# The expert lookup: similarity products between pick groups, two early applications, and five small operations moved from VectorE to ScalarE and GpSimd

## The chip, the cores and the metric

The kernel runs on one core of a Trainium2 chip. The core has engines that run side by side and meet at semaphores: TensorE (PE, matrix products; PEld is its weight load), VectorE (DVE), ScalarE (ACT), GpSimd (POOL) and SyncE (SP), the last mostly for DMAs. The metric is the device time of one execution in microseconds, lower is better; it is given as the median of several runs. A separate execution is recorded by the hardware profiler.

## The reference

Input is x (1 x 4096 x 256). Layer 0 is a layer norm, a linear "agent" attention and eight routed experts; layer 1 is a layer norm, a 16-head causal attention with ALiBi bias, and a lookup of experts by product keys, whose SiLU gates the attention's output. The change lies in that lookup:

```python
q = (xn @ wq.T).reshape(B, N, 2, HEADS, DIM_KEY).transpose(2, 0, 1, 3, 4)
sim = jnp.einsum('pbnhd,hkpd->pbnhk', q, keys)
sx, ix = jax.lax.top_k(sim[0], TOPK)            # 16 of 64, 8 heads, 2 sides
sy, iy = jax.lax.top_k(sim[1], TOPK)
all_scores = (sx[..., :, None] + sy[..., None, :]).reshape(B, N, HEADS, TOPK * TOPK)
scores, pk = jax.lax.top_k(all_scores, TOPK)    # 16 of the 256 pairs
indices = jnp.take_along_axis(all_indices, pk, axis=-1)
h = jnp.einsum('bnd,bnhkd->bnhk', xn, table_down[indices])
h = jax.nn.gelu(h, approximate=False) * jax.nn.softmax(scores, axis=-1)
out = jnp.einsum('bnhk,bnhkd->bnd', h, table_up[indices])
x = x + s * silu(out)                           # s: the attention's output
```

## The kernel before, in words

`lookup_experts` handles 32 tiles of 128 rows in a software pipeline. Step i finds the keys of tile i, spreads the choice of tile i-1, multiplies and sums tile i-2, and combines tile i-3 with the residual. Steps 3 to 30 are a loop (`Fori`), the rest is written out; each engine has its own hand-written order (`step` in each engine's block), and semaphores tie them together. The tables of the used 4096 experts stay in SBUF; instead of a gather, products with all of them are formed and one-hot matrices pick.

TensorE, in the order of its queue: the `ps_down` products of tile i-2 with the down table (L1579, 64 products, 128 passes in the trace); 16 products that sum the decoded column offset into `ps_turn` (L1586); a transpose of the softmax weights (L1590); the similarity products `ps_sims` of tile i+1 (`sims`, L1557, 4 products, 8 passes); after `high` the row and column numbers (L1596, L1598) and the weights' lower part (L1601, L1602), which together are called the turn here; two pick groups; 16 products `ps_turn` from `past` (L1610), called the offsets; six more pick groups; the `ps_up` products (L1620, 32 products, 64 passes). A pick group g (`pick`, L1567) multiplies the one-hots A and B of 16 tokens into one of two PSUM banks; it waits until group g-2 has been read.

VectorE: `find` (from L1718) takes the 16 best of 64 similarities per head and side in two rounds of MAX8, MAX_INDEX and MATCH_REPLACE, forms the 50 possible sums (`cand`, L1744), takes the 16 best of these in two rounds (`best`, `pos`), and decodes the place into row and column: `past` (L1774), a product with `m.steps` (L1780), `off16` (L1783), `past` again, a second product (L1788). Between these stand the eight applications (`fill`, `apply`, L1797: G times the picked weights, one for each pick group). `weigh` (from L1697) makes the softmax weights, and `spread_out` (from L1800) builds B (L1805 to L1809) and A (L1811). Five small operations stand between: the gate product (`apply_gate`, L1821), the key conversion (L1740), `rise` (L1748), the residual sum (`add_residual`, L1825) and the scores below the best, `e` (L1770). `Chain` (`ch`) orders VectorE behind its own results: `link` waits at once, `start` and `wait` allow work between.

ScalarE: eight GELUs (L1646), `whT` (L1650), the widening of `rise` to `m.steps` (L1653), four widening copies `rowX`, `colX`, `whX`, `wlX` (L1658 to L1662; `c_tc` counts the last), the copy of the next similarities (`copy_sims`, L1638), the exponential of `e` (L1667) and the SiLU gate (L1671). GpSimd only issues the output DMA (L1682). SyncE loads the transposed rows of the next tiles and the two residual tiles (L1528 to L1540).

Of the kernel before, what the change touches and what calls it, by code (L numbers as in the profile page):

```python
# [11 lines left out]
P = 128  # L12
# [1270 lines left out]
PH = 8  # L1283
# [155 lines left out]
def lookup_experts(nc, mem, d, m):  # L1439
# [36 lines left out]
    c_rise = Count(mem, "rises_given", 1, 1)  # L1476
# [9 lines left out]
    c_turn = Count(mem, "choice_transposed", 1)  # L1486
    c_tc = Count(mem, "choice_copied", 1, 1)
# [35 lines left out]
    with nc.Block() as block:  # L1523
# [23 lines left out]
        def _(pe):  # L1547
# [4 lines left out]
            def sims(i):  # L1552
                wait(pe, c_xs, i, 16)
                wait(pe, c_S, i - 1, 1)
                for h in range(2):
                    for c in range(CC):
                        last = mm(ps_s[:, h * 512:(h + 1) * 512], xs[:, c, :], m.wk[:, c, h * 512:(h + 1) * 512],  # L1557
                                  start=(c == 0), stop=(c == CC - 1))
                last.then_inc(c_sims.sem, 1)
# [11 lines left out]
            def step(i, peeled):  # L1571
# [10 lines left out]
                if spread:  # L1582
                    wait(pe, c_dec, i - 1, 1)
                    wait(pe, c_tc, i - 2, 1)
# [6 lines left out]
                if ahead:  # L1591
                    sims(i + 1)
# [10 lines left out]
                if finish:  # L1603
                    wait(pe, c_ab, i - 2, 1)
                    pick(i - 2, 0, 2)
                if keys:
                    wait(pe, c_past, i, 1)
                    wait(pe, c_tc, i - 1, 1)
# [4 lines left out]
                if finish:  # L1613
                    pick(i - 2, 2, NP)
# [8 lines left out]
            sims(0)  # L1623
# [6 lines left out]
        def _(act):  # L1630
            act.sem_inc(c_g.sem, c_g.credit)
            act.sem_inc(c_oc.sem, 1)
            act.sem_inc(c_tc.sem, 1)

# [5 lines left out]
            def step(i, peeled):  # L1640
# [10 lines left out]
                if keys:  # L1651
                    wait(act, c_rise, i, 1)
# [24 lines left out]
        def _(pool):  # L1677
            def step(i, peeled):
                keys, spread, finish, ahead, close = stages(i, peeled)
                if close:  # L1680
                    wait(pool, c_fin, i - 3, 2)
                    pool.dma_start(out_t[:, bass.ds(i - 3, 1), :], x1[:, :]).then_inc(c_k.sem, 16)  # L1682

            run(pool, step)

        @block.vector
        def _(vec):
# [4 lines left out]
            vec.sem_inc(c_rise.sem, 1)  # L1692
# [331 lines left out]
```

## Time and profile before

| | us |
|---|---|
| median of 3 runs (4230.04 to 4233.5) | 4233.48 |
| the profiled execution | 4247.95 |
| its span | 4246.3 |
| VectorE busy in the span | 3295.5 (78%) |
| TensorE busy | 3734.1 (88%) |
| ScalarE busy | 2047.2 (48%) |
| GpSimd busy | 102.4 (2%) |

The span runs from the first to the last instruction of the profiled execution, whose own time is 1.65 us longer. That execution took 14.5 us more than the median of the runs. The share of busy time is an average over all stages; the lookup begins near 2530 us. Rows are written: engine, line of the code, operation, what it writes and reads, how many; in square brackets the idle time of the engine ahead of it and what ended it.

### The profile page before, as it was taken

The page shows a single profiled execution, that of the slowest core. Times are in us where ns is not written, and L with a number is a line of the kernel's source. Part 1 is how long each engine was busy: PE and PEld are TensorE (multiplying, and loading weights), DVE is VectorE, ACT ScalarE, POOL GpSimd, SP SyncE. Part 2 cuts the span into 40 slices and gives each one's busy share as a digit, 9 for nine tenths or more (in the row PEclk, how much of TensorE's full clock was granted, in tenths as well). Part 3 has the DMA queues.
Part 4 walks back from the last instruction along what each step waited for, and adds up shares of the span by engine and source line. Part 5 has one row for each costly group of instructions (what it writes and reads, how often), then busy time and mean ns, then how long its engine had stood idle before and what let it go on. Part 6 is the DMA issues. An engine that isn't in the chain of part 4 may idle for free. (4 is left out here: it accounts for less than half of the span.)

```text
span 4246.3 us, 91745 instructions
## 1 busy us (share of the span) xinstructions
PE 3734.1 (88%) x36173; PEld 2446.2 (58%) x36173; DVE 3295.5 (78%) x10883; ACT 2047.2 (48%) x2306; POOL 102.4 (2%) x140
## 2 busy tenths in 40 slices
PE   5899718999999999999999984888888888888889
PEld 4688615334333333333333344877778877778778
DVE  4122364888888888888888529999999999999994
ACT  2011122377877787878787723333333333333331
POOL 0200110000000000000000000000000000000000
PEclk8799859699999999999999976899989999988889
DMA  2477643101010101010100030000000000000000
GB/s 105 172 296 294 220 156 107 49 1 18 1 18 1 18 1 18 1 18 1 18 1 1 1 129 7 13 12 12 12 12 12 12 12 12 12 14 16 14 10 11
DMA packets 94896, 196.00 MB, mean 46 GB/s; under 512 B 15976, under 2 KB 75664, under 8 KB 81552
## 3 DMA queue, kind: packets, MB, share of 16 engines
q1 hardware_dynamic: 84016, 166.63, 12.5%
q0 software_dynamic: 4608, 12.59, 0.9%
q10 hardware_dynamic: 6048, 13.63, 0.9%
q8 instruction: 160, 2.62, 0.3%
q14 instruction: 64, 0.52, 0.0%
HBM read 152.97 MB, written 39.85 MB: 45 GB/s over the span
## 5 line engine op out<-in xcount | busy, mean ns | idle before, releaser
L1085 DVE TENSOR_REDUCE mxc<-sq 128x1 f32<-128x512 f32 (+3 forms) x2304 | 1397.8, 642 | 241.9 <-PE sq L1140 141.7
L1007 ACT ACTIVATE pT<-st,abias_pair 128x1024 f32<-128x1024 f32 (+1 forms) x1152 | 1224.0, 1067 | 355.1 <-PE st L1158 211.7
L1140 PE MATMUL sq<-ka,qa 54*128 54x512 f16 (+3 forms) x2304 | 827.3, 377 | 28.6 <-DVE mxc L1085 19.0
L1158 PE MATMUL st<-qa,ka 54*128 54x512 f16 (+1 forms) x2304 | 787.8, 379 | 19.1 <-ACT pT L1007 18.1
L1185 PE MATMUL o<-pT,vpair 128*32 128x256 f32 x8704 | 709.3, 398 | 3.3 <-ACT o_sb L1023 2.8
L1158 PEld LDWEIGHTS st<-qa,ka 54*128 54x128 f16 x2304 | 202.4, 93 | 587.5 <-issue 459.7
L1620 PE MATMUL ps_up<-arena,G 128*128 128x256 f32 x2048 | 478.3, 397 | 25.1 <-DVE G L1797 25.1
L1579 PE MATMUL ps_down<-xh_t,arena 128*128 128x128 f32 x4096 | 472.8, 277 | 5.3 <-ACT G L1646 5.3
L1579 PEld LDWEIGHTS ps_down<-xh_t,arena 128*128 128x128 f32 x4096 | 466.8, 193 | 12.7 <-ACT G L1646 11.1
L1620 PEld LDWEIGHTS ps_up<-arena,G 128*128 128x128 f32 x2048 | 407.0, 200 | 86.9 <-DVE G L1797 28.5
L1671 ACT ACT_TABLE_LOAD x32 | 41.1, 1283 | 637.1 <-PE ps_up L1620 637.0
L1185 PEld LDWEIGHTS o<-pT,vpair 128*32 128x32 f32 x8704 | 174.3, 109 | 244.0 <-issue 228.7
L1140 PEld LDWEIGHTS sq<-ka,qa 54*128 54x128 f16 x2304 | 209.0, 93 | 170.6 <-DVE mxc L1085 124.4
L1811 DVE TENSOR_TENSOR A<-rowX,iota 128x4096 f16<-128x4096 f16 x128 | 284.5, 2285 | 0.0
L1567 PE MATMUL ps_pick<-B,A 128*128 128x32 f16 x8192 | 239.9, 184 | 42.5 <-DVE G L1797 42.4
L1646 ACT ACTIVATE G<-ps_down 128x512 f32<-128x512 f32 x256 | 150.3, 597 | 243.6 <-PE ps_down L1579 243.1
L1567 PEld LDWEIGHTS ps_pick<-B,A 128*128 128x128 f16 x8192 | 230.4, 101 | 50.9 <-DVE G L1797 48.9
L1797 DVE TENSOR_TENSOR G<-ps_pick,G 128x512 f32<-128x512 f32 x256 | 173.3, 687 | 33.9 <-PE ps_pick L1567 29.3
L612 ACT ACTIVATE h<-ps_h,tab 128x128 f32<-128x128 f32 x160 | 45.6, 368 | 306.0 <-PE ps_h L540 306.0
L1653 ACT COPY steps<-rise 128x4096 f16<-128x4096 f16 x32 | 115.4, 3605 | 90.4 <-DVE rise L1748 90.4
L540 PEld LDWEIGHTS ps_h<-xe,w 128*128 128x128 f32 x1280 | 152.0, 195 | 4.2 <-DVE xe L578 2.3
L540 PE MATMUL ps_h<-xe,w 128*128 128x128 f32 x1280 | 152.5, 279 | 1.6 <-DVE xe L578 1.6
(251 smaller groups left out, 4367.6 us busy)
## 6 DMA issues: line engine op xcount, KB each, us to landing
w<-in_w SPq DMA_DIRECT2D x80, 1024.0 KB
kq<-halves SPq DMA_DIRECT2D x8, 1024.0 KB, 3.9
ka<-kq SPq DMA_DIRECT2D x48, 128.0 KB
qa<-kq SPq DMA_DIRECT2D x48, 128.0 KB
sorted_x<-blank SPq DMA_DIRECT2D x5, 1024.0 KB, 9.0
xs<-sorted_x SPq DMA_DIRECT2D x40, 128.0 KB
sorted_y<-y ACTq DMA_DIRECT2D x40, 128.0 KB, 1.7
x_rows<-in_x SPq DMA_DIRECT2D x4, 1024.0 KB, 9.1
```

The source lines that it names most:

```text
L540: last = mm(ps_h[b % 2][:, f // 4, (f % 4) * P:(f % 4 + 1) * P], w1[b][:, c, f * P:(f + 1) * P], xe[b % 2][:, c, :], start=(c == 0), stop= ...
L1007: nc.scalar.activation(pT[s % 4][:, :, q0:], st[:, s % 2, :, q0:], ACT.Exp, bias=abias[u][:, hd, kt:kt + 1]).then_inc(c_exp.sem, 1)
L1085: nc.vector.tensor_reduce(mxc[b % 2][:, hd, a, k:k + 1], sq[:, n % 2, 0:w], AXX, ALU.max).then_inc(c_max.sem, 1)
L1140: last = mm(sq[:, n % 2, 0:w], m.qa[uu][used, q:q + P], m.ka[uu][used, k * QB:k * QB + w], start=True, stop=(k < b))
L1158: last = mm(st[:, s % 2, j, q0:], m.ka[u][used, kt * P:(kt + 1) * P], m.qa[u][used, b * QB + q0:(b + 1) * QB], start=True, stop=(r < 0))
L1185: last = mm(o4[r:r + 32, lo:hi], m.vpair[u][:, GK * g + j, hd, :], pT[(s + hd) % 4][:, j, lo:hi], start=(g == 0 and part == 0), stop=(g == ...
L1567: last = mm(ps_p[g % 2][:, j, :], A[:, k, :], B[:, half, k, :], start=(half == 0), stop=(half == 1))
L1579: last = mm(ps_h[g % 2][:, j, :], m.down[:, c, g * HB + j, :], xh[:, c, :], start=(c == 0), stop=(c == CC - 1))
L1620: last = mm(ps_o[:, 0:C], G[:, j, :], m.up[:, j, :], start=(j == 0), stop=(j == JJ - 1))
L1646: nc.scalar.activation(G[:, g * HB:(g + 1) * HB, :], ps_h[g % 2][:, :, :], ACT.Gelu).then_inc(c_g.sem, 1)
L1797: v.tensor_tensor(part, ps_p[g % 2][:, :, :].rearrange("p t j -> p j t"), part, ALU.mult).then_inc(c_w.sem, 1)
L1811: last = v.tensor_tensor(A[:, k:k + P // 4, :].rearrange("p t (g r) -> p t g r", r=RL), rowX[:, k:k + P // 4, :].unsqueeze(2).broadcast_to ...
```

## The change

The five small operations leave VectorE. The key conversion goes to ScalarE (counted by the new `c_key`); `rise`, `e` (counted by the new `c_below`), the gate product and the residual sum go to GpSimd. ScalarE's exponential now stands ahead of `copy_sims`, and a new count `c_tt` is raised after `colX`, so that TensorE's offsets no longer wait for all four copies. Applications 0 and 1 move up into `find`, behind the second round of `best` and behind the last MAX_INDEX; the others move up by one place. TensorE's four similarity products move from ahead of the turn to between the pick groups.

```diff
-            def sims(i):
-                wait(pe, c_xs, i, 16)
-                wait(pe, c_S, i - 1, 1)
-                for h in range(2):
-                    for c in range(CC):
-                        last = mm(ps_s[:, h * 512:(h + 1) * 512], xs[:, c, :], m.wk[:, c, h * 512:(h + 1) * 512],
-                                  start=(c == 0), stop=(c == CC - 1))
-                last.then_inc(c_sims.sem, 1)
+            def sims(i, lo, hi):
+                if lo == 0:
+                    wait(pe, c_xs, i, 16)
+                    wait(pe, c_S, i - 1, 1)
+                for part in range(lo, hi):
+                    h, c = divmod(part, CC)
+                    last = mm(ps_s[:, h * 512:(h + 1) * 512], xs[:, c, :], m.wk[:, c, h * 512:(h + 1) * 512],
+                              start=(c == 0), stop=(c == CC - 1))
+                if hi == 2 * CC:
+                    last.then_inc(c_sims.sem, 1)
...
                 if spread:
                     wait(pe, c_dec, i - 1, 1)
-                    wait(pe, c_tc, i - 2, 1)
+                    wait(pe, c_tt, i - 2, 1)
...
-                if ahead:
-                    sims(i + 1)
...
                 if finish:
                     wait(pe, c_ab, i - 2, 1)
                     pick(i - 2, 0, 2)
+                if ahead:
+                    sims(i + 1, 0, 2)
+                if finish:
+                    pick(i - 2, 2, 3)
+                if ahead:
+                    sims(i + 1, 2, 3)
+                if finish:
+                    pick(i - 2, 3, 4)
                 if keys:
                     wait(pe, c_past, i, 1)
-                    wait(pe, c_tc, i - 1, 1)
+                    wait(pe, c_tt, i - 1, 1)
...
                 if finish:
-                    pick(i - 2, 2, NP)
+                    pick(i - 2, 4, 5)
+                if ahead:
+                    sims(i + 1, 3, 4)
+                if finish:
+                    pick(i - 2, 5, NP)
...
                 if keys:
+                    wait(act, c_val, i, 1)
+                    nc.scalar.copy(key[:, :, 1:, :].rearrange("p s a h -> p s h a"),
+                                   idx[:, :, :].rearrange("p (s h) a -> p s h a", s=2)).then_inc(c_key.sem, 1)
                     wait(act, c_rise, i, 1)
...
-                    nc.scalar.copy(colX[:, :, :], ps_t[:, 1, :].unsqueeze(2).broadcast_to([P, P, JL]))
+                    nc.scalar.copy(colX[:, :, :], ps_t[:, 1, :].unsqueeze(2).broadcast_to([P, P, JL])
+                                   ).then_inc(c_tt.sem, 1)
...
+                if keys:
+                    wait(act, c_below, i, 1)
+                    nc.scalar.activation(e[:, :, :], e[:, :, :], ACT.Exp).then_inc(c_e.sem, 1)
                 if ahead:
                     copy_sims(i + 1)
-                if keys:
-                    wait(act, c_top, i, 1)
-                    nc.scalar.activation(e[:, :, :], e[:, :, :], ACT.Exp).then_inc(c_e.sem, 1)
...
                 if close:
+                    wait(pool, c_oc, i - 3, 1)
+                    wait(pool, c_rows, i - 3, 32)
+                    nc.gpsimd.tensor_tensor(s1[:, :], s1[:, :], gate[:, :], ALU.mult).then_inc(c_fin.sem, 1)
+                    wait(pool, c_fin, i - 3, 1)
+                    nc.gpsimd.tensor_tensor(x1[:, :], x1[:, :], s1[:, :], ALU.add).then_inc(c_fin.sem, 1)
+                if keys:
+                    wait(pool, c_key, i, 1)
+                    nc.gpsimd.tensor_tensor(rise[:, :, :, :], key[:, :, 1:, :], key[:, :, 0:TOP, :],
+                                            ALU.subtract).then_inc(c_rise.sem, 1)
+                if close:
                     wait(pool, c_fin, i - 3, 2)
                     pool.dma_start(out_t[:, bass.ds(i - 3, 1), :], x1[:, :]).then_inc(c_k.sem, 16)
-
+                if keys:
+                    wait(pool, c_top, i, 1)
+                    nc.gpsimd.tensor_tensor(e[:, :, :], best[:, :, :], best[:, :, 0:1].broadcast_to([P, PH, TOP]),
+                                            ALU.subtract).then_inc(c_below.sem, 1)
...
                 vec.sem_inc(c_val.sem, 1)
-                gated()
-                ch.start(v.tensor_copy(key[:, :, 1:, :].rearrange("p s a h -> p s h a"),
-                                       idx[:, :, :].rearrange("p (s h) a -> p s h a", s=2)))
...
                 ch.link(last)
-                v.tensor_tensor(rise[:, :, :, :], key[:, :, 1:, :], key[:, :, 0:TOP, :],
-                                ALU.subtract).then_inc(c_rise.sem, 1)
-                added()
                 split_before()
...
                     last = v.max(out=best[:, h, 8:16], in_=cand[:, h, :])
-                ch.link(last)
+                ch.start(last)
+                fill(0)
+                ch.wait()
...
-                ch.link(last)
-                v.tensor_tensor(e[:, :, :], best[:, :, :], best[:, :, 0:1].broadcast_to([P, PH, TOP]), ALU.subtract)
+                ch.start(last)
+                fill(1)
+                ch.wait()
...
```

Where this moves instructions on VectorE, from the second round of `best` to the second product (the written-out step after the loop; the loop's order is the same). Before:

```order
L1768 MAX_INDEX pos<-best,cand 128x8 x8
L1770 TENSOR_TENSOR e<-best 128x128
L1771 CAST pos<-pos 128x128
L1774 TENSOR_TENSOR past<-pos,first 128x2048
L1797 TENSOR_TENSOR G<-ps_pick,G 128x32x16
L1780 TENSOR_TENSOR prod<-past,steps 128x2048
L1797 TENSOR_TENSOR G<-ps_pick,G 128x32x16
L1783 CAST off<-ps_turn 128x128
L1784 TENSOR_TENSOR past<-off,ranks 128x2048
L1797 TENSOR_TENSOR G<-ps_pick,G 128x32x16
L1788 TENSOR_TENSOR prod<-past,steps 128x2048
L1797 TENSOR_TENSOR G<-ps_pick,G 128x32x16 x2
```

With the change (the line numbers are those of the new file; `G<-ps_pick,G` is an application):

```order
L1792 MAX best<-cand 128x8 x8
L1826 TENSOR_TENSOR G<-ps_pick,G 128x32x16
L1798 MAX_INDEX pos<-best,cand 128x8 x8
L1826 TENSOR_TENSOR G<-ps_pick,G 128x32x16
L1802 CAST pos<-pos 128x128
L1805 TENSOR_TENSOR past<-pos,first 128x2048
L1810 TENSOR_TENSOR prod<-past,steps 128x2048
L1826 TENSOR_TENSOR G<-ps_pick,G 128x32x16
L1813 CAST off<-ps_turn 128x128
L1814 TENSOR_TENSOR past<-off,ranks 128x2048
L1826 TENSOR_TENSOR G<-ps_pick,G 128x32x16
L1818 TENSOR_TENSOR prod<-past,steps 128x2048
```

Two applications stand ahead of `past` instead of behind it, one instead of two between `past` and `off16`, and one instead of two behind the second product.

On TensorE, in the loop, from the similarity products to the last pick group. Before:

```order
L1557 MATMUL ps_sims<-wk,xs_t 128x512 x4
L1596 MATMUL ps_turn<-high,scaled 128x128
L1598 MATMUL ps_turn<-scaled,prod 128x128 x16
L1596 MATMUL ps_turn<-high,scaled 128x128
L1598 MATMUL ps_turn<-scaled,prod 128x128 x16
L1601 MATMUL ps_up<-ident,wgt 128x128
L1602 MATMUL ps_up<-whT,scaled 128x128
L1567 MATMUL ps_pick<-B,A 128x32 x64
L1610 MATMUL ps_turn<-pos,scaled 128x128
L1610 MATMUL ps_turn<-past,scaled 128x128 x15
L1567 MATMUL ps_pick<-B,A 128x32 x192
```

With the change, from the end of the turn (`ps_pick` x32 is one pick group):

```order
L1605 MATMUL ps_up<-whT,scaled 128x128
L1572 MATMUL ps_pick<-B,A 128x32 x64
L1509 ISA
L1561 MATMUL ps_sims<-wk,xs_t 128x512 x2
L1572 MATMUL ps_pick<-B,A 128x32 x32
L1561 MATMUL ps_sims<-wk,xs_t 128x512
L1572 MATMUL ps_pick<-B,A 128x32 x32
L1621 MATMUL ps_turn<-pos,scaled 128x128
L1621 MATMUL ps_turn<-past,scaled 128x128 x15
L1572 MATMUL ps_pick<-B,A 128x32 x32
L1561 MATMUL ps_sims<-wk,xs_t 128x512
L1572 MATMUL ps_pick<-B,A 128x32 x96
```

The four similarity products, ahead of the turn before, now stand two, one and one between pick groups; four pick groups instead of two stand ahead of the offsets.

On GpSimd, in the loop, where only the output DMA stood (ISA and REGISTER_ALU belong to waits):

```order
L1703 TENSOR_TENSOR s_t<-s_t,gate 128x256
L1509 ISA
L1705 TENSOR_TENSOR x_t<-x_t,s_t 128x256
L1509 REGISTER_ALU
L1708 TENSOR_TENSOR rise<-key 128x256
L1509 REGISTER_ALU
L1712 ISA
L1712 DMA out<-x_t 128x256
L1509 REGISTER_ALU
L1715 TENSOR_TENSOR e<-best 128x128
```

The DMA now stands behind `rise` of the tile three further on.

## Rows read from the trace of the kernel before

**Rows 1.** Stretches: us, busy of PE, PEld, DVE, ACT, POOL, granted clock, DMA

```profile
2900.00:3100.00 200.00, 176.82 (x2092) 159.70 (x2090) 192.42 (x888) 69.06 (x76) 2.16 (x4) 0.90 0.04 11
...
3568.00:3579.00 11.00, 7.78 (x209) 7.42 (x210) 10.50 (x17) 2.36 (x3) 0.00 (x0) 0.54 0.00 0
```

**Rows 2.** Timeline of VectorE, the step from 3542.94: start, us, what, [idle before]

```profile
3542.94 1.24 DVE L1722 MAX8 val<-S 128x8 f32<-128x64 f32 x9
...
3557.49 0.42 DVE L1821 TENSOR_TENSOR s_t<-s_t,gate 128x256 f32<-128x256 f32 x1 [0.34 <-DVE idx L1736]
...
3558.16 1.19 DVE L1744 TENSOR_TENSOR cand<-val 128x128 f32<-128x128 f32 x7
3559.39 0.29 DVE L1748 TENSOR_TENSOR rise<-key 128x256 f16<-128x256 f16 x1
...
3559.93 0.28 DVE L1712 TENSOR_SCALAR high<-ps_turn 128x128 f16<-128x128 f32 x1
...
3564.38 0.99 DVE L1764 MAX8 best<-cand 128x8 f32<-128x50 f32 x8
3567.09 0.29 DVE L1770 TENSOR_TENSOR e<-best 128x128 f32<-128x128 f32 x1
3567.30 0.22 DVE L1771 CAST pos<-pos 128x128 f16<-128x128 uint32 x1
3567.66 1.23 DVE L1774 TENSOR_TENSOR past<-pos,first 128x2048 f16<-128x2048 f16 x1
...
3571.14 0.28 DVE L1783 CAST off<-ps_turn 128x128 f16<-128x128 f32 x1
...
3576.15 0.69 DVE L1797 TENSOR_TENSOR G<-ps_pick,G 128x512 f32<-128x512 f32 x1 [0.34 <-PE ps_pick L1567]
...
3594.23 2.12 DVE L1722 MAX8 val<-S 128x8 f32<-128x64 f32 x16
```

**Rows 3.** VectorE's first MAX8 in the first and the last full step

```profile
2667.93 2.12 DVE L1722 MAX8 val<-S 128x8 f32<-128x64 f32 x16
...
4109.55 2.12 DVE L1722 MAX8 val<-S 128x8 f32<-128x64 f32 x16
```

**Rows 4.** Groups by line, the lookup: busy us, mean ns | idle before

```profile
L1768 DVE MATCH_VALUE_LOAD pos<-best,cand 128x8 f32 x240 | 17.8, 74 | 4.4
```

**Rows 5.** Timeline of TensorE, the same step

```profile
3556.07 1.06 PE L1586 MATMUL ps_turn<-scaled,prod 128*128 128x128 f16 x16
...
3557.07 3.60 PE L1557 MATMUL ps_sims<-wk,xs_t 128*128 128x512 f32 x8
...
3562.74 1.75 PE L1567 MATMUL ps_pick<-B,A 128*128 128x32 f16 x64
3568.95 0.29 PE L1610 MATMUL ps_turn<-pos,scaled 128*128 128x128 f16 x1 [4.45 <-DVE past L1774]
3569.03 1.81 PE L1610 MATMUL ps_turn<-past,scaled 128*128 128x128 f16 x15
```

**Rows 6.** TensorE: `up` as a group and in two steps, `high` in the last

```profile
L1620 PE MATMUL ps_up<-arena,G 128*128 128x256 f32 x2048 | 478.3, 397 | 25.1 <-DVE G L1797 25.1
...
3373.53 14.08 PE L1620 MATMUL ps_up<-arena,G 128*128 128x256 f32 x64 [0.78 <-DVE G L1797]
...
4127.15 0.23 PE L1596 MATMUL ps_turn<-high,scaled 128*128 128x128 f16 x1 [3.23 <-DVE high L1712]
...
4145.59 16.99 PE L1620 MATMUL ps_up<-arena,G 128*128 128x256 f32 x64 [0.79 <-DVE G L1797]
```

**Rows 7.** Timeline of ScalarE, the same step as rows 2

```profile
3559.72 3.61 ACT L1653 COPY steps<-rise 128x4096 f16<-128x4096 f16 x1 [2.17 <-DVE rise L1748]
...
3564.98 1.01 ACT L1659 CAST colX<-ps_turn 128x1024 f16<-128x1024 f32 x1
```

**Rows 8.** Groups of GpSimd: a copy and a fill, both in the attention

```profile
L990 POOL COPY vpair<-vall 128x1088 f32<-128x1088 f32 x8 | 9.2, 1145 | 1399.8 <-PE o L1185 1305.4 <-PEq L1233 94.4
...
L829 POOL MEMSET vall<- 128x512 f32 x1 | 1.0, 1004 | 78.9 <-POOLq L186 78.9
```

More of the change, by code:

```diff
@@ L1475, in lookup_experts @@
     c_top = Count(mem, "pairs_found", 1, 1)
-    c_rise = Count(mem, "rises_given", 1, 1)
+    c_key = Count(mem, "keys_converted", 1)
+    c_rise = Count(mem, "rises_given", 1)
+    c_below = Count(mem, "scores_below_best", 1)
     c_wide = Count(mem, "rises_widened", 1)
@@ L1486, in lookup_experts @@
     c_turn = Count(mem, "choice_transposed", 1)
+    c_tt = Count(mem, "rows_columns_widened", 1, 1)
     c_tc = Count(mem, "choice_copied", 1, 1)
@@ L1621, in step @@
                     last.then_inc(c_o.sem, 1)
-            sims(0)
+            sims(0, 0, 2 * CC)
             for i in range(2):
@@ L1633, in _ @@
             act.sem_inc(c_tc.sem, 1)
+            act.sem_inc(c_tt.sem, 1)
             def copy_sims(i):
@@ L1680, in step @@
                 if close:
+                    wait(pool, c_oc, i - 3, 1)
[8 more added lines that the diff above has]
+                if close:
                     wait(pool, c_fin, i - 3, 2)
                     pool.dma_start(out_t[:, bass.ds(i - 3, 1), :], x1[:, :]).then_inc(c_k.sem, 16)
+                if keys:
+                    wait(pool, c_top, i, 1)
+                    nc.gpsimd.tensor_tensor(e[:, :, :], best[:, :, :], best[:, :, 0:1].broadcast_to([P, PH, TOP]),
+                                            ALU.subtract).then_inc(c_below.sem, 1)
+            pool.wait_ge(zeroed, 1)
             run(pool, step)
@@ L1691, in _ @@
             vec.sem_inc(c_dec.sem, 1)
-            vec.sem_inc(c_rise.sem, 1)
             vec.sem_inc(c_w.sem, c_w.credit)
@@ L1712, in split, with find @@
                 v.tensor_scalar(high[:, :], ps_t[:, 2, :], float(JJ), None, ALU.is_ge).then_inc(c_high.sem, 1)
-            def find(i, fill, split_before, gated, added):
+            def find(i, fill, split_before):
                 wait(vec, c_S, i, 1)
@@ L1775, in find @@
                                 m.first[:, :, :], ALU.is_ge).then_inc(c_past.sem, 1)
-                fill(0)
                 wait(vec, c_past, i, 1)
@@ L1780, in find @@
                 v.tensor_tensor(prod[:, 0, :, :], past[:, :, :], m.steps[:, 0, :, :], ALU.mult)
-                fill(1)
+                fill(2)
                 wait(vec, c_off, i, 1)
@@ L1785, in find @@
                                          m.rank[:, :, :], ALU.is_ge))
-                fill(2)
+                fill(3)
                 ch.wait()
                 v.tensor_tensor(prod[:, 1, :, :], past[:, :, :], m.steps[:, 1, :, :], ALU.mult)
-                fill(3)
             def apply(i, lo, hi):
@@ L1816, in spread_out @@
                 last.then_inc(c_ab.sem, 1)
-            def apply_gate(i):
-                wait(vec, c_oc, i, 1)
-                wait(vec, c_rows, i, 32)
-                v.tensor_tensor(s1[:, :], s1[:, :], gate[:, :], ALU.mult).then_inc(c_fin.sem, 1)
-            def add_residual(i):
-                wait(vec, c_fin, i, 1)
-                v.tensor_tensor(x1[:, :], x1[:, :], s1[:, :], ALU.add).then_inc(c_fin.sem, 1)
-            WEIGH, FIND, SPREAD = 2, 13, 2
+            WEIGH, FIND, SPREAD = 2, 12, 2
             FILLED = 4
@@ L1841, in step @@
                 fill = lambda g: apply(i - 2, g, g + 1) if finish else None
-                gated = lambda: apply_gate(i - 3) if close else None
-                added = lambda: add_residual(i - 3) if close else None
                 split_before = lambda: split(i - 1) if spread else None
                 if keys:
-                    base = part(find, i, base, FIND, fill, split_before, gated, added)
+                    base = part(find, i, base, FIND, fill, split_before)
                     fill(FILLED)
@@ L1850, in step @@
                 else:
-                    gated()
-                    added()
                     split_before()
```

## Prediction

> **What bounds the kernel now.** Read the stretches of 200 us first. The change touches only the lookup, which fills the last 1700 us, and there VectorE is busy for 192.42 of 200 us and TensorE for 176.82 [rows 1]. So in this stage VectorE is the first suspect, TensorE the second. The page's share over the whole span (78% and 88%) would have said the opposite, because the attention ahead of it has other limits.
>
> Next take one step apart on VectorE's timeline. S is the start of its first MAX8, 3542.94; the next step's is at 3594.23 [rows 2], so this step lasts 51.29 us. From the first step with all its parts to the last, 28 steps lie between 2667.93 and 4109.55 [rows 3]: 51.49 each. VectorE goes from one instruction to the next with almost no hole: the largest are 0.34 ahead of the gate product and 0.34 ahead of the sixth application of weights (G) [rows 2].
>
> TensorE has slack. In this step its 16 products for `ps_turn` end at S+14.19 (3557.13) [rows 5], and VectorE reads them (`high`) only at S+16.99 [rows 2]: 2.8 us late. But TensorE also waits: 4.45 us for `past` [rows 5]. Behind that wait the granted clock is 0.54, about 1.2 GHz, for the pick stretch [rows 1], and the products ahead of `off16`, 16 in all, last until 3570.84 [rows 5], 1.9 us, where 16 products at 2.4 GHz take 1.06 [rows 5]. Some `up` products start at the lower clock: one lasts 16.99 instead of 14.08; all 32 take 478.3 us, 14.95 each [rows 6]. The 2.8 us hide most of that today.
>
> So one step is a loop on VectorE: find, decode with the eight applications between, weigh, build B and A, find again. TensorE runs up, down and turn beside B, A and find, about 3 us shorter.
>
> **The change, part by part, on VectorE.** Costs are from one start to the next, since instructions overlap.
> - Five small operations leave: the gate product and the key conversion, 0.67 together (3557.49 to 3558.16); `rise` and the residual sum, 0.54 (3559.39 to 3559.93); `e`, 0.21 (3567.09 to 3567.30) [rows 2]. Sum 1.42.
> - The wait ahead of the gate product is 0.34 [rows 2], that ahead of other chained operations 0.15 (4.4 us in 30) [rows 4]. With the waits for gate and rows gone, 0.19 is won.
> - Application 0 goes into the wait behind the second round of `best`, application 1 behind the last MAX_INDEX. The first covers a hole of 0.15 [rows 4]. The second covers a smaller one, and `past` loses its cover in exchange: counted at nothing.
> - Applications 3 and 4 ran together behind the second product; now 3 stands one product earlier, so pick 5, which waits for 3, starts over a microsecond sooner. The 0.34 ahead of the sixth application [rows 2] should vanish.
> - A wait is added. `off16` stood 3.48 behind the start of `past`, with two applications between [rows 2]. Now one lies between, and VectorE arrives at about 2.99, while TensorE's products end 3.18 behind it at 1.2 GHz (3570.84) [rows 5]. The price is 0 (2.4 GHz) to 0.23; I take the middle, 0.12. What is queued behind is the rest of the step.
>
> Sum: 1.42 + 0.19 + 0.15 + 0.34 - 0.12 = 1.98. A quiet step goes from 51.29 to 49.31.
>
> **Are the early applications fed?** `high` moves up by 0.67 + 0.54 + 0.19 to S+15.59. TensorE no longer has the similarity products in front of it; it starts at about S+15.9. From the end of those products to the first pick it took 2.07 (3560.67 to 3562.74), and two pick groups took 1.75 [rows 5]: pick 0 is ready at about S+18.9, pick 1 at S+19.8. Application 0 is due at S+21.0 (3564.38 less 1.40, plus 0.99) [rows 2]. There is room even with the turn at 1.2 GHz, some 1.7 us more. The similarity products, 3.60 in all [rows 5], now fill holes between picks; on the path they cost nothing as long as pick 5 finds its place. The cover is over 1 us wide; without it, a quarter of the products, 0.9, would be paid.
>
> **The way over ScalarE and GpSimd.** The conversion on ScalarE I put between 0.4 and 0.74 us and `rise` on GpSimd between 0.3 and 1.0: GpSimd's rows are 1145 ns for 1088 copied columns and 1004 for 512 written ones [rows 8], so 1.05 to 1.96 ns per column. `steps` then starts near S+16.3, where it stood at S+16.8. From its start to the end of the column copy 6.27 us pass (3559.72 to 3565.99) [rows 7]; TensorE needs that by the end of `past`, about S+25.4. Nothing, with 3 us of cover. `e` on GpSimd, then the exponential, are due when `den` begins, some 7 us behind `past`: nothing. The output DMA stands behind `rise` on GpSimd's queue now, at about the same time as before; the loads on SyncE's queue behind it have most of a step. The last step's gate, sum and DMA are uncovered; two operations on GpSimd cost 0.5 us more once.
>
> **Two prices the trace does not show.** First, the slower `up`. The slack of `high` shrinks from 2.8 to 1.4. I counted 11 of the 29 full steps with an `up` over 15.5 us, on average 2.2 above 14.08; the mean of all and the two ends are in [rows 6]. Each would pass 0.8 on: 0.30 per step on average (bounds 0, and 1.6 if every `up` took 16.99). Second, GpSimd's compute beside VectorE, of which no row exists. `e` falls on `past`, which is on the path; between nothing and 0.6 us (two reads of 128 columns at 1.96 ns, and a handover) I take 0.15.
>
> The Trainium skill, "SBUF — State Buffer", section "Who interferes with whom", speaks against the change here: a VectorE operation with two SBUF inputs and a GpSimd operation that reads SBUF lock each other out entirely. By that `e` waits out `past` and then holds the product: 0.3 to 0.6 per step instead of 0.15, and the sum would lose 4 to 13 us. No row before shows it.
>
> **Sum.** Mean step 49.31 + 0.30 + 0.15 = 49.76 against 51.49: 1.73, times 29 steps, 50.2 us. The first two steps have no applications, no gate and no sum: 0.75 each, 1.5. The third lacks gate and sum: 1.1. Less 0.5 at the end: 52.3. The profiled execution (4247.95 us, span 4246.3) would come to 4195.7; the median of the three runs, 4233.48, is 14.5 lower, and I take the same difference from it: **4181 us**. About 0.2%, 8.5 us, is what a measurement of this kernel can tell from no change.
>
> **Rivals.**
> - **TensorE becomes the bound by its clock.** For: TensorE will stand still for about 1.3 us ahead of `high`, and where it stood 3.23 us there (the last step, with no similarity products) an `up` of 16.99 followed [rows 6]. Against: the picks now have products between them, and no hole is over 1.5 us. If every `up` takes 16.99, the turn products end at S+17.1, `high` waits 1.6, the step is 51.06: 0.43 x 29 + 2.6, **4218 us**.
> - **The early applications are not fed in time** (sums behind the applications, a turn at 1.2 GHz and a late `high`). Then only the removed work counts: 1.42 + 0.19 - 0.45 + 0.20 (51.49 less 51.29, the slow steps of before) = 1.36, and the applications wait up to 0.7 for their picks: 0.66 to 1.36, the middle 1.0 x 29 + 2.1: **4202 us**. Against: the 2.1 us of room above.
> - **GpSimd holds VectorE up (slower).** Four operations per step; three of 256 columns, one of 128. With two inputs each column at 1.05 to 1.96 ns [rows 8] they take 1.9 to 3.5 us. If VectorE stands still for all of it, the gain of 1.88 (1.73 plus the 0.15 counted) is lost from 1.88 us on. At the middle, 2.7, a step is 0.82 longer: **4257 us**. Against: `rise` and the two for the gate fall beside MAX8, MAX_INDEX and MATCH_REPLACE. The Trainium skill's rule from "SBUF — State Buffer" is this case at its worst, though that page exempts VectorE operations with one SBUF input.
> - **The change does not do what it says:** the work leaves VectorE, but the way ScalarE, GpSimd, ScalarE and back is over 3 us longer than thought, and the wait comes back at `off16`: **4233 us**.
>
> **Chances.** Forecast 0.58, own range 4166 to 4200. TensorE's clock 0.17; early applications unfed 0.12; GpSimd holds VectorE 0.08; nothing won 0.05. Faster by over 0.2%: 0.58 + 0.17 + 0.12 = 0.87; within: 0.05; slower: 0.08. The range goes from 4166 (a gain of 2.1 plus 0.2 in all 29 steps) to 4218, which takes in the clock case; the last two, 0.13, are left out, with a little of each end.
>
> **What would show it.** MAX8 of successive steps 49.3 to 50.2 apart; `high` about 1.4 us earlier in the step; no idle time ahead of the sixth application; applications 0 and 1 without a wait for picks; a short wait for `ps_turn` ahead of `off16`. The clock case shows as idle time of VectorE ahead of `high`; the GpSimd case as longer `cand`, `past` or product. Wrong would be a step of 51 us or more, or VectorE idle for a microsecond ahead of the first product (`steps` late).

## The result and the profile after

The changed kernel takes **4164.47 us**, the median of four runs (4161.39 to 4166.97), against 4232.35 for the kernel before on the same chip: 67.9 us less, a ratio of 0.984 (95% interval 0.982 to 0.986). The forecast was 4181 with a range from 4166 to 4218: faster, as said, but 1.5 us below the low end.

The profiled execution took 4166.97 us. Two lines of its page, the engines' shares and the `up` products:

```profile
PE 3710.3 (89%) x36173; PEld 2398.7 (58%) x36173; DVE 3241.1 (78%) x10723; ACT 2089.4 (50%) x2338; POOL 184.0 (4%) x268
...
L1635 PE MATMUL ps_up<-arena,G 128*128 128x256 f32 x2048 | 482.8, 399 | 25.1 <-DVE G L1826 25.1
```

VectorE's share is the one of before; GpSimd's grew from 102.4 to 184.0 us, and `up` did not get shorter (478.3 before, [rows 6]). The step shows what happened. VectorE's timeline, the first and last full step and the one from 3585.53:

```profile
2646.25 0.35 DVE L1756 MAX8 val<-S 128x8 f32<-128x64 f32 x2
...
3585.53 0.35 DVE L1756 MAX8 val<-S 128x8 f32<-128x64 f32 x2
...
3599.89 0.99 DVE L1775 TENSOR_TENSOR cand<-val 128x128 f32<-128x128 f32 x7
3600.91 0.29 DVE L1746 TENSOR_SCALAR high<-ps_turn 128x128 f16<-128x128 f32 x1
...
3606.28 0.67 DVE L1826 TENSOR_TENSOR G<-ps_pick,G 128x512 f32<-128x512 f32 x1
...
3608.32 0.68 DVE L1826 TENSOR_TENSOR G<-ps_pick,G 128x512 f32<-128x512 f32 x1
3608.90 0.22 DVE L1802 CAST pos<-pos 128x128 f16<-128x128 uint32 x1
3609.27 1.47 DVE L1805 TENSOR_TENSOR past<-pos,first 128x2048 f16<-128x2048 f16 x1
3610.78 1.22 DVE L1810 TENSOR_TENSOR prod<-past,steps 128x2048 f16<-128x2048 f16 x1
...
3612.52 0.28 DVE L1813 CAST off<-ps_turn 128x128 f16<-128x128 f32 x1
...
3617.46 0.69 DVE L1826 TENSOR_TENSOR G<-ps_pick,G 128x512 f32<-128x512 f32 x1 [0.16 <-PE ps_pick L1572]
...
3634.53 0.35 DVE L1756 MAX8 val<-S 128x8 f32<-128x64 f32 x2
...
4030.07 0.22 DVE L1756 MAX8 val<-S 128x8 f32<-128x64 f32 x1
```

This step lasts 49.00 us, where 51.29 stood [rows 2]; the 28 steps from 2646.25 to 4030.07 take 49.42 each, where 51.49 stood [rows 3]. `high` comes 15.38 behind the first MAX8 (16.99 before), and `off16` follows no wait, though the forecast had added one. Two durations moved that nobody edited: `cand` 0.99 (1.19 before) and `past` 1.47 (1.23 before).

On TensorE, the same step, the offsets and the last pick groups; the last row is an `up` three steps earlier, in the step from 3436.16, and the second fence shows what it did to VectorE in the step behind it:

```profile
3610.87 1.00 PE L1621 MATMUL ps_turn<-past,scaled 128*128 128x128 f16 x15
3612.66 0.96 PE L1572 MATMUL ps_pick<-B,A 128*128 128x32 f16 x32 [0.79 <-DVE G L1826]
...
3616.46 1.77 PE L1572 MATMUL ps_pick<-B,A 128*128 128x32 f16 x64 [0.77 <-DVE G L1826]
...
3469.64 17.14 PE L1635 MATMUL ps_up<-arena,G 128*128 128x256 f32 x64 [0.78 <-DVE G L1826]
```

```profile
3502.51 0.29 DVE L1746 TENSOR_SCALAR high<-ps_turn 128x128 f16<-128x128 f32 x1 [2.01 <-PE ps_turn L1591]
```

The offsets take 1.00 us (1.81 before, [rows 5]): the pick stretch now runs at the higher clock (granted 1.00 from 3608 to 3619). But behind it TensorE still falls back in many steps: 16 of the 32 `up` last 15.5 to 17.1 us instead of 14.08, and then VectorE can wait ahead of `high`, here 2.01 us: that step takes 50.97. So the mean is 0.42 above the undisturbed step.

The profiles account for 64 of the 68 us: 1441.62 - 1383.82 = 57.8 in the 28 full steps; 4.6 in the steps ahead of the first full one (128.10 us before, 123.46 after, from the lookup's first MAX8 on); 1.5 behind the last MAX8 (136.75 and 135.23). What remains is of the size by which the runs differ. The stage ahead of the lookup, whose code is the same in every kernel here, ends anywhere between 2518.0 and 2542.4 us in the fourteen profiles (between 2440 and 2460 us the granted clock was 0.50 in the profile of before, which reached the lookup at 2539.8, and 0.97 in that of the changed kernel, which reached it at 2522.8). Totals therefore scatter by some 20 us, and the experiments are read in steps first.

### The profile page after: what moved, and what is told of

Read it like the earlier page. It is cut to its first block and busy times, and to the rows that moved or that the text cites. A ratio compares the mean times of both kernels' runs of the same rounds, so it can differ in the third digit from the quotient of the medians.

```text
span 4165.3 us, 91861 instructions
## 1 busy us (share of the span) xinstructions
PE 3710.3 (89%) x36173; PEld 2398.7 (58%) x36173; DVE 3241.1 (78%) x10723; ACT 2089.4 (50%) x2338; POOL 184.0 (4%) x268
## 5 line engine op out<-in xcount | busy, mean ns | idle before, releaser
L1185 PE MATMUL o<-pT,vpair 128*32 128x256 f32 x8704 | 697.4, 392 | 3.3 <-ACT o_sb L1023 2.8
L1635 PE MATMUL ps_up<-arena,G 128*128 128x256 f32 x2048 | 482.8, 399 | 25.1 <-DVE G L1826 25.1
L1572 PEld LDWEIGHTS ps_pick<-B,A 128*128 128x128 f16 x8192 | 220.1, 96 | 134.5 <-DVE G L1826 129.2
L1163 PE MATMUL st<-below_masked,from_one 64*128 64x128 bf16 (+1 forms) x1024 | 152.0, 244 | 0.0
```

Source lines behind the costliest of these rows:

```text
L1163: last = mm(st[:, s % 2, j, q0:q0 + w], m.from_one[half, y, :], m.below_masked[half, y, QB - w:], start=False, stop=(y == 1))
L1185: last = mm(o4[r:r + 32, lo:hi], m.vpair[u][:, GK * g + j, hd, :], pT[(s + hd) % 4][:, j, lo:hi], start=(g == 0 and part == 0), stop=(g == ...
L1572: last = mm(ps_p[g % 2][:, j, :], A[:, k, :], B[:, half, k, :], start=(half == 0), stop=(half == 1))
L1635: last = mm(ps_o[:, 0:C], G[:, j, :], m.up[:, j, :], start=(j == 0), stop=(j == JJ - 1))
```

## The experiments

Twelve runs on three chips, five rounds each. "Undisturbed" is the step without idle time ahead of `high` (in e7 and e8 it holds 0.47 of waiting for a pick group; e3 has only one such step, ahead of the full ones, with 0.44 of other waits in it), "mean" that of 28 full steps, `up` the sum of all 32:

| kernel | undisturbed step | mean step | `up`, us | ratio to before, 95% interval |
|---|---|---|---|---|
| before | 51.29 | 51.49 | 478.3 | 1 |
| changed | 49.00 | 49.42 | 482.8 | 0.984 (0.982 to 0.986) |
| e1_work_only | 49.70 | 51.13 | 524.0 | 0.998 (0.997 to 1.000) |
| e2_order_only | 50.55 | 50.58 | 493.8 | 0.994 (0.991 to 0.996) |
| e3_sims_back | 49.71 | 51.20 | 506.1 | 0.999 (0.997 to 1.001) |
| e4_key_on_vector | 49.95 | 50.24 | 498.6 | 0.992 (0.989 to 0.994) |
| a_again (changed) | 48.98 | 49.29 | 476.4 | 0.985 (0.983 to 0.987) |
| e5_e_early | 48.62 | 49.17 | 489.0 | 0.984 (0.982 to 0.986) |
| e7_busy_early | 49.18 | 49.18 | 450.6 | 0.983 (0.981 to 0.985) |
| e8_busy | 49.54 | 49.62 | 450.6 | 0.986 (0.984 to 0.988) |
| f1_work_busy | 49.59 | 49.59 | 450.6 | 0.986 (0.983 to 0.988) |
| f2_before_busy | 51.15 | 51.18 | 450.6 | 0.999 (0.997 to 1.000) |
| f3_two_holes | 48.62 | 48.62 | 450.6 | **0.978 (0.975 to 0.980)** |
| f4_sims_spread | 48.62 | 48.62 | 453.1 | **0.980 (0.978 to 0.983)** |

### The change taken apart

**The moved work without the order.** Against the changed kernel, TensorE's order and the places of the applications go back:

```diff
+                if ahead:
+                    sims(i + 1, 0, 4)
                 if spread:
                     wait(pe, c_high, i - 1, 1)
...
-                    pick(i - 2, 5, NP)
+                    pick(i - 2, 2, NP)
...
                     last = v.max(out=best[:, h, 8:16], in_=cand[:, h, :])
-                ch.start(last)
-                fill(0)
-                ch.wait()
+                ch.link(last)
```

> Only the five operations move to ScalarE and GpSimd; TensorE's order and the places of the eight applications are those of the kernel before. My theory (the conversion cost VectorE 0.54 us, not 0.33, since the writes of every second 16-bit column also slowed `cand`; `past` gets 0.24 longer beside `e`): 1.42 + 0.21 + 0.19 - 0.24 = 1.58 per step, 49 us over 31 steps, about 4184 us. Rival A (the conversion cost what its start-to-start time says, `past` as long as before): 1.61 per step less the lateness of `high`, about 4190 us with `cand` at 1.2. Rival B (the work moved is worth little without the new order, since the way over ScalarE and GpSimd or the slow `up` products eat it): above 4200 us. In the profile: `cand` 0.99 by my theory, 1.19 by rival A; the granted clock of the pick stretch near 0.54 as before.

Measured: 4225.3 against 4226.2 us. The first undisturbed steps take 49.70, 1.59 less than before, where my theory gave 1.58, but they last for two steps only. Then `up` grows to 16.63 and the step, within seven more, to 51.20, where it stays. TensorE, the granted clock of three stretches (the number ahead of the DMA share) and VectorE in the step from 3729.87:

```profile
3755.78 0.23 PE L1615 MATMUL ps_turn<-pos,scaled 128*128 128x128 f16 x1 [1.81 <-DVE past L1791]
...
3758.11 1.04 PE L1572 MATMUL ps_pick<-B,A 128*128 128x32 f16 x32 [0.44 <-DVE G L1814]
3760.17 1.03 PE L1572 MATMUL ps_pick<-B,A 128*128 128x32 f16 x32 [1.02 <-DVE G L1814]
...
3765.54 16.64 PE L1625 MATMUL ps_up<-arena,G 128*128 128x256 f32 x64 [0.78 <-DVE G L1814]
```

```profile
3757.00:3760.00 3.00, 1.71 (x58) 1.50 (x54) 2.97 (x5) 2.60 (x4) 0.00 (x0) 0.51 0.00 0
3760.00:3766.00 6.00, 4.35 (x129) 4.11 (x130) 5.53 (x11) 0.00 (x0) 0.00 (x0) 0.50 0.00 0
3766.00:3770.00 4.00, 4.00 (x11) 3.10 (x11) 3.97 (x2) 0.00 (x0) 0.00 (x0) 0.50 0.00 0
```

```profile
3744.23 0.99 DVE L1765 TENSOR_TENSOR cand<-val 128x128 f32<-128x128 f32 x7
3746.71 0.29 DVE L1736 TENSOR_SCALAR high<-ps_turn 128x128 f16<-128x128 f32 x1 [1.50 <-PE ps_turn L1591]
```

This is the forecast's first rival in pure form: it put the step at 51.06 with 1.6 us of waiting ahead of `high`. TensorE has holes of 1.81, 0.44, 1.02 and more, runs from there at half its clock (0.50, that is 1.2 GHz) and carries this 4 us into `up`. VectorE's saving becomes idle time. My theory and rival A missed the total; rival B allowed for it, and of its two reasons the slow `up` is the true one.

**The order without the work.** The five operations go back to VectorE (their lines as in the kernel before), and with them `c_key`, `c_below` and GpSimd's block.

```diff
+                gated()
+                ch.start(v.tensor_copy(key[:, :, 1:, :].rearrange("p s a h -> p s h a"),
+                                       idx[:, :, :].rearrange("p (s h) a -> p s h a", s=2)))
...
-                    nc.gpsimd.tensor_tensor(rise[:, :, :, :], key[:, :, 1:, :], key[:, :, 0:TOP, :],
-                                            ALU.subtract).then_inc(c_rise.sem, 1)
```

> Only the order moves (two early applications, similarity products between pick groups, the offsets waiting for two copies); the five operations stay on VectorE. My theory: what the order gives on VectorE is the wait behind `best` (0.15), the wait ahead of the sixth application (0.34) and about 0.13 in the weights, 0.5 to 0.6 per step: 15 to 18 us, 4214 to 4218 us. Rival (most of the gain came from the order, through TensorE's clock in the pick stretch): below 4205 us. In the profile: granted clock near 1.00 in the pick stretch and no wait ahead of the decoded offset by both; `cand` 1.19, `past` 1.23.

Measured: 4203.8 us. That is below the rival's bound, but the kernel before took only 4226.2 on this chip; the gain of 22.3 us stands between the two. The step decides: 50.55 undisturbed, 0.74 less. `up` is even longer than before (493.8 us), so it did not give this. The pick stretch runs at the higher clock here (offsets 1.00 us); in the kernel before that alone is worth 0.14 (f2: 51.29 to 51.15), which leaves about 0.6 for the order on VectorE. `high` stands at 17.0 again, late enough to hide every `up` up to 16.9.

**The similarity products alone put back** ahead of the turn:

```diff
+                if ahead:
+                    sims(i + 1, 0, 4)
                 if spread:
...
-                if ahead:
-                    sims(i + 1, 0, 2)
                 if finish:
-                    pick(i - 2, 2, 3)
...
+                    pick(i - 2, 2, 4)
```

> The changed kernel with the four similarity products whole again, ahead of the turn; the early applications and the moved operations stay. My theory (the products between the pick groups keep TensorE at its higher clock until the offsets): the pick stretch falls to the lower clock, the 16 offset products take about 1.8 us, VectorE waits 0.2 to 0.5 us ahead of the decoded offset; on top the turn ends as late as before and slow `up` products pass on more: 0.2 to 0.5 per step, 4170 to 4180 us. Rival (the place of these products doesn't matter, only the moved work does): 4164 us.

Measured: 4228.2 us, and the **whole gain is gone**. I had the direction right and the size wrong, 4170 to 4180. The offsets run at the lower clock again, `up` follows, and the step is 51.20 from the eighth full step to the end. VectorE and TensorE in the step from 3734.15:

```profile
3750.26 0.29 DVE L1738 TENSOR_SCALAR high<-ps_turn 128x128 f16<-128x128 f32 x1 [0.77 <-PE ps_turn L1591]
3756.76 0.69 DVE L1818 TENSOR_TENSOR G<-ps_pick,G 128x512 f32<-128x512 f32 x1 [1.05 <-PE ps_pick L1572]
```

```profile
3761.38 1.81 PE L1617 MATMUL ps_turn<-past,scaled 128*128 128x128 f16 x15
...
3769.83 15.90 PE L1627 MATMUL ps_up<-arena,G 128*128 128x256 f32 x64 [0.78 <-DVE G L1818]
```

An `up` of 15.90 is 1.82 too long, and here all of it reaches VectorE, in two places: 0.77 ahead of `high` and 1.05 ahead of application 0, whose picks stand behind the similarity products and the turn. That second wait is the forecast's rival of early applications that are not fed. The wait for the offsets and those behind it make up the rest of 51.20 - 49.00.

### Two prices on VectorE

**The key conversion back on VectorE**, `rise` still on GpSimd:

```diff
...
+                v.tensor_copy(key[:, :, 1:, :].rearrange("p s a h -> p s h a"),
+                              idx[:, :, :].rearrange("p (s h) a -> p s h a", s=2)).then_inc(c_key.sem, 1)
```

> The changed kernel with the key conversion alone back on VectorE, at its old place; `rise` stays on GpSimd. My theory (0.33 by itself and 0.21 through the following seven operations of `cand`): 0.54 x 31 steps = 17 us, 4181 us; `cand` at 1.19 to 1.23. Rival (only its start-to-start time): 0.33 x 31 = 10 us, 4175 us; `cand` at 0.99, which would have been fast for another reason (the gate product or `rise` gone).

Measured: 4198.5 us, where 4181 was expected; the undisturbed step is 49.95, 0.95 longer than the changed kernel's, not 0.54. VectorE and GpSimd in the step from 3719.06:

```profile
3733.41 0.75 DVE L1770 CAST key<-idx 128x256 f16<-128x256 uint32 x1
3733.76 1.62 DVE L1774 TENSOR_TENSOR cand<-val 128x128 f32<-128x128 f32 x7
```

```profile
3734.24 0.64 POOL L1705 TENSOR_TENSOR rise<-key 128x256 f16<-128x256 f16 x1 [11.58 <-DVE key L1770]
```

The conversion itself is 0.35 from start to start. `cand` takes 1.62: 0.99 without the conversion ahead of it (after, e1), 1.21 behind it (e2, where GpSimd runs nothing beside it), and 0.41 more here. The seven operations of `cand`, taken apart by size (mean ns behind the bar), show where: the first two rows are before and after, the next two this kernel, the last after again.

```profile
L1744 DVE TENSOR_TENSOR cand<-val 128x128 f32<-128x128 f32 x1 | 0.5, 506 | 0.0
L1775 DVE TENSOR_TENSOR cand<-val 128x128 f32<-128x128 f32 x1 | 0.3, 294 | 0.1
...
L1774 DVE TENSOR_TENSOR cand<-val 128x128 f32<-128x128 f32 x1 | 0.5, 515 | 0.0
L1774 DVE TENSOR_TENSOR cand<-val 128x40 f32<-128x40 f32 x1 | 0.6, 630 | 0.0
L1775 DVE TENSOR_TENSOR cand<-val 128x40 f32<-128x40 f32 x1 | 0.2, 193 | 0.0
```

Two of the seven are longer and the others are not. The first starts 0.35 into the conversion, which lasts 0.75, and takes 0.52 instead of 0.29. The third runs beside `rise` on GpSimd and takes 0.63 instead of 0.19. So the conversion cost 0.35 + 0.22: my theory had the size, but not the way, since in the kernel before six of the seven operations are as fast behind it as without it. The rest is GpSimd's.

**`e` released earlier**, so that GpSimd works beside MAX_INDEX and not beside `past`; with it, for comparison on that chip, the changed kernel itself:

```diff
                 fill(0)
                 ch.wait()
+                vec.sem_inc(c_top.sem, 1)
...
-                vec.sem_inc(c_top.sem, 1)
```

> The changed kernel itself, on the chip of the three runs beside it. 0.984 of the kernel before, as measured first (0.982 to 0.986): with that kernel at 4226 us, 4159 us. Steps of 49.00 us where `up` takes 14.08, of 50.2 to 51.0 behind an `up` of about 17.

> The changed kernel with the scores below the best (`e` on GpSimd) released right behind the second round of `best`, so that they run beside MAX_INDEX and not beside `past`. My theory (GpSimd beside a VectorE operation with two inputs costs VectorE time): `past` back from 1.47 to 1.23, the quiet step 48.76, 0.24 x 31 = 7 us below the changed kernel, unless the clock pattern moves. Rival A (`past` is longer because it is no longer covered by an application, whatever GpSimd does): 1.47 stays, no change. Rival B (the step is set by TensorE's clock, not by VectorE): `past` shorter, the mean step within 0.1 of the changed kernel's.

Measured: 4178.9 us for the changed kernel, 4169.7 with `e` early. `past` is back at 1.22 us:

```profile
3565.84 0.21 DVE L1803 CAST pos<-pos 128x128 f16<-128x128 uint32 x1
3566.08 1.22 DVE L1804 TENSOR_TENSOR past<-pos,first 128x2048 f16<-128x2048 f16 x1
```

The undisturbed step is 48.62, 0.36 less: 0.25 from `past`, and 0.13 between `pos` and `past`, where the raise of the count stood (0.37 from start to start after, 0.24 here). The mean gains only 0.12, since more `up` products are slow (489.0 us): rival A fell, rival B is half of the truth. The slow ones come in a fixed order here: 16.8, 15.6, 14.08, 14.08 and 15.8 follow each other step by step, over and over.

The Trainium skill, "SBUF — State Buffer", section "Who interferes with whom", says that a VectorE operation with two SBUF inputs and a GpSimd operation that reads SBUF exclude each other. The trace agrees in kind: `past` lost 0.24 to 0.25 us to an `e` of 0.40, `cand` 0.41 to a `rise` of 0.64. That is about six tenths of GpSimd's recorded time; whether the lock leaves the rest free, or a GpSimd operation only reads in that part of it, no run shows.

### TensorE kept busy

An unused product writes 128 columns into a bank that the next `ps_down` products overwrite; nobody reads it. With `e` early, ten behind each of the pick groups 5, 6 and 7, and the same without `e` early:

```diff
-                    pick(i - 2, 5, NP)
+                    for g in range(5, NP):
+                        pick(i - 2, g, g + 1)
+                        for k in range(10):
+                            mm(ps_h[0][:, 0, :], m.scaled[:, 0, :], m.scaled[:, 0, :], start=True, stop=True)
```

> As e5, and TensorE gets ten unused products of 128 columns behind each of pick groups 5, 6 and 7, so that it works through its holes ahead of the `up` products (their output is overwritten later). Theory of the clock (the slow `up` products follow from holes in TensorE's work ahead of them): nearly every `up` takes 14.08, the step is the quiet one, 48.76 to 48.8 throughout, 12 to 13 us below e5. Rival A (the slow `up` products have another cause): the same share of slow ones, no change. Rival B (the unused products delay picks and `up`, 30 x 0.06 = 1.8 us more work): each `up` starts up to 0.6 us later, no gain or some us slower.

> The changed kernel with the unused products of e7 alone. Theory of the clock: nearly every `up` takes 14.08, step 49.0 throughout, 12 us below the changed kernel. Rival (no influence on the clock): 0. Rival (they delay the picks): some us above.

Measured: 4171.8 and 4184.4 us, no gain over e5 and the changed kernel, yet **every** `up` takes 14.08 in both (450.6 us in 32). The gain is paid back at one place: groups 6 and 7 had run without a hole, and the products between them make VectorE wait for group 7:

```profile
3578.84 0.69 DVE L1828 TENSOR_TENSOR G<-ps_pick,G 128x512 f32<-128x512 f32 x1 [0.47 <-PE ps_pick L1572]
```

Theory and rival B were both true. So the next kernel, again with `e` early, fills only holes that exist, behind groups 5 and 7:

```diff
...
+                        for k in range((0, 0, 0, 0, 0, 10, 0, 10)[g]):
```

> The changed kernel with `e` early, and ten unused products behind pick groups 5 and 7 alone, not behind 6, where they had delayed group 7 by 0.55 us. Theory: every `up` at 14.08 and no delayed pick, step 48.62 throughout: (49.29 - 48.62) x 29 = 19 us below the changed kernel, ratio to the kernel before 0.980. Rival (two filled holes are not enough): some `up` products of 15.5 to 17, mean step 48.9 to 49.2, as with `e` early alone.

Measured: 4140.9 us, ratio 0.978; all 28 full steps between 48.59 and 48.63. Against the changed kernel (49.29 in a_again) that is 0.67 per step, for `e` early and the filling together. Against e5, which lacks only the filling (49.17), twice ten products of 0.72 us save 0.55.

The last kernel does it with useful work: the similarity products in eight pieces of 256 columns, `e` early, nothing unused.

```diff
-                    h, c = divmod(part, CC)
-                    last = mm(ps_s[:, h * 512:(h + 1) * 512], xs[:, c, :], m.wk[:, c, h * 512:(h + 1) * 512],
+                    h, c = divmod(part, CC)
+                    last = mm(ps_s[:, h * 256:(h + 1) * 256], xs[:, c, :], m.wk[:, c, h * 256:(h + 1) * 256],
...
+                    pick(i - 2, 5, 6)
+                if ahead:
+                    sims(i + 1, 6, 7)
+                if finish:
+                    pick(i - 2, 6, NP)
+                if ahead:
+                    sims(i + 1, 7, 8)
```

> The changed kernel with `e` early, and no unused products: the similarity products, cut into eight of 256 columns, stand 3, 1, 2, 1 and 1 behind pick groups 1, 2, 4, 5 and 7. Theory of the clock: useful work in the two holes ahead of `up` does what the unused products did, step 48.6 to 48.8, ratio 0.980 to 0.982. Rival A (about half a microsecond in each hole is too little): mixed `up` products, mean step 49.0 to 49.2. Rival B (similarities ready 3 us later hold up the copy, or eight products cost more than four): picks or the next MAX8 wait, step above 49.2.

Measured: 4159.1 us, ratio 0.980, the same 48.62 in every step; what separates its total from f3's lies within the scatter of the stage ahead (the runs of both kernels fall near 4140 and near 4159). Its one slow `up`, 16.65, stands in the step of the last tile, where no next tile's similarity products fill the holes. TensorE in one step: what were holes of 0.77 and 0.78 ahead of groups 6 and 7 and of `up` are two of 0.24 and 0.25; behind it the granted clock of the pick stretch and the start of `up`:

```profile
3859.67 0.68 PE L1561 MATMUL ps_sims<-wk,xs_t 128*128 128x256 f32 x2
3860.59 1.77 PE L1572 MATMUL ps_pick<-B,A 128*128 128x32 f16 x64 [0.24 <-DVE G L1832]
3862.21 0.68 PE L1561 MATMUL ps_sims<-wk,xs_t 128*128 128x256 f32 x2
3863.14 14.08 PE L1642 MATMUL ps_up<-arena,G 128*128 128x256 f32 x64 [0.25 <-DVE G L1832]
```

```profile
3856.00:3862.00 6.00, 4.83 (x127) 3.98 (x127) 5.81 (x11) 0.34 (x2) 0.00 (x0) 1.00 0.00 0
3862.00:3868.00 6.00, 5.75 (x40) 4.78 (x37) 5.93 (x6) 1.01 (x1) 0.00 (x0) 1.00 0.08 22
```

Two controls remained: the same filling in the kernel with only the moved work (24 ahead of the offsets, 14, 10 and 10 behind groups 3, 4 and 7) and in the kernel before (40, and 6, 10, 10):

```diff
                     pick(i - 2, 0, 2)
+                    wait(pe, c_g, i - 2, NH)
+                    for k in range(24):
+                        mm(ps_h[0][:, 0, :], m.scaled[:, 0, :], m.scaled[:, 0, :], start=True, stop=True)
...
```

> The kernel with only the five operations moved (its steps settled at 51.20 us, each `up` at 16.63), and unused 128-column products on TensorE in its holes: 24 ahead of the offsets, 14, 10 and 10 behind pick groups 3, 4 and 7. Theory of the clock (the gain of the moved work is real, 1.59 us per step, and is lost through `up` at the lower clock): `up` 14.08, `high` near 15.4 into the step, step 49.70 throughout, 28 x 1.5 = 42 us below the same kernel without the products, 0.988 to 0.990 of the kernel before. Rival (the moved work itself brings nothing, the way over ScalarE and GpSimd is what holds the step at 51.2): step 51.2, ratio 0.998 as before.

> The kernel before, with unused products in TensorE's holes: 40 ahead of the offsets, 6, 10 and 10 behind pick groups 3, 4 and 7. Theory (in the kernel before VectorE sets the step and the slow `up` products are hidden but for a few): `up` 14.08 throughout, step 51.29, 0.2 x 29 = 6 us at most, ratio 0.998 to 1.000. Rival (the clock alone would have brought what the change brought): step near 50, ratio below 0.992.

Measured: 4180.3 us (0.986) and 4231.5 us (0.999). The moved work alone, worth nothing in e1, brings 1.56 per step (51.15 to 49.59) as soon as TensorE stays at its clock; the clock alone brings 0.3 to the kernel before. Of these two, neither wins much without the other.

## Why the forecast was near, and where it failed

- **The bound** was read rightly: VectorE sets the step. f2 shows it, where every `up` runs at the higher clock and next to nothing is gained.
- **The term that failed is the undisturbed step**: 49.31, with 0.15 for GpSimd 49.46, and 49.00 measured. Four entries of the sum, per step:
  - the five operations at 1.42: the conversion was priced from start to start, but the first operation of `cand`, which started beside it, was 0.2 longer for it (`cand` went from 1.19 to 0.99): about 0.2 too little;
  - the wait at `off16`, -0.12: it is not there, because the offsets run at the higher clock (1.00 us): 0.12;
  - the sixth application's wait at 0.34: from `off16` to B it is 7.43 before and 6.35 after, of which 0.60 is the application that left: 0.48. No wait is left ahead of the sixth application, 0.16 ahead of the seventh;
  - GpSimd beside `past` at 0.15: 0.24, against the forecast. The two early applications, counted at 0.15 together, make up for it with about 0.1.
- **The slow `up`** was put at 0.30 per step and took 0.42; this error hid 0.12 of the 0.46. Of the sum of 52.3, the 28 steps gave 57.8 instead of 48.4, and the ends 6.1 instead of 3.9: the early steps gain more than counted, and the last one pays nothing. The other 4 us of the 67.9 are not placed by the profiles.
- **ScalarE and GpSimd** stayed hidden. GpSimd's four operations took 2.5 us, inside the 1.9 to 3.5 expected. ScalarE was slower than thought: the conversion took 1.33 to 1.36 us (0.4 to 0.74 expected), so `steps` starts at 16.55 of the step instead of 16.3; nobody waits for it:

```profile
3600.02 1.33 ACT L1669 CAST key<-idx 128x256 f16<-128x256 uint32 x1
3602.08 3.60 ACT L1672 COPY steps<-rise 128x4096 f16<-128x4096 f16 x1 [0.73 <-POOL rise L1708]
```

- **The clock rival** had 17% at 4218 us. It is what happens as soon as the similarity products stand ahead of the turn (e1, e3). The argument against it, products between the picks, was the right one; but the sum gave their move no worth of its own. It carries the gain: in e1, without it, 1.50 of the 1.59 saved end as waiting ahead of `high`. What it does is fill TensorE's holes: in f1 the products stay ahead of the turn, unused ones fill the holes, and the moved work is worth 1.56. The second rival, early applications not fed, had 12%; the changed kernel shows no wait there, but e3 does (1.05 us).

What stays open: which `up` is slow in the changed kernel, and why e1 and e3, with different orders, settle on the same 51.20. The rows show that the clock falls behind holes in TensorE's work and that filling them ends it, not how it decides.

## What to carry to other kernels

Work taken off the bounding engine counts only if the next engine keeps its pace: ask where TensorE will stand still once the other side is faster, and put its own free-standing products into those holes, cut to their size, rather than in one block. A filled hole must have been a hole: ten products between two pick groups that ran back to back cost as much as the clock gave. And price an operation with its neighbours: take it from a kernel where it is absent, not from one start to the next.

## What the hardware showed that I had not expected

- e1 and e3 settle on a step of 51.20 and keep it within 0.01 us for twenty steps and more, though `up` takes 16.63 in one and 15.90 in the other.
- With four holes of 0.77 to 0.80 us in the changed kernel's pick stretch half of the `up` are slow, up to 17.1 us instead of 14.08. Ten products (0.72 us) in two of them suffice against it (f3, with `e` early).
- An operation that starts on VectorE before the one ahead of it has ended can be longer for it: the first of `cand` takes 0.51 us beside the conversion and 0.29 without it, so the time from start to start prices the conversion too low.
- GpSimd needs 0.72 to 0.73 us for a sum or product of 256 f32 columns, 0.62 to 0.64 in f16, 0.40 for 128 f32 columns.
